# Repeated slots of stacked queries and keys copied inside the stack; the first layer's bias made early, in tiles not yet used

### What does this kernel compute?

```python
x = L0_attn_x
xn = _layernorm(x, axis=-1)
x = x + _L0_attn_ref(xn, ...) + _L0_ffn_ref(xn, ...)
xn = _layernorm(x, axis=-1)
x = x + _L1_attn_ref(xn, ...) + _L1_ffn_ref(xn, ...)
...
# the bias of _L0_attn_ref
causal = (k_pos[None, :] <= q_pos[:, None]).astype(jnp.float32)
dist_pol = (k_pos[None, :] - q_pos[:, None]) / float(MAX_SEQ_LEN) * causal
pol = jnp.clip(polarity_direction, -1.0, 1.0)
polarity_bias = pol[:, None, None] * dist_pol[None, :, :]
dist_gtp = jnp.maximum(q_pos[:, None] - k_pos[None, :], 0.0)
gamma = jnp.clip(gtp_gamma, 0.0001, None)
gtp = jnp.exp(-gamma[:, None, None] * dist_gtp[None, :, :]) * causal[None, :, :]
scores = scores + polarity_bias[None] + (1.0 - gtp[None]) * NEG
...
# the attention of width 16 (_mha in _L0_ffn_ref, and _L1_attn_ref)
scores = jnp.einsum('bhqd,bhkd->bhqk', q, k) / jnp.sqrt(jnp.float32(HD))
```

### Which lines change?

Of the six slots only the first with each part (high, middle, low) is now filled from `parts`, 12 copies of 128 KB. The others are copied inside `qs` or `ks`, five copies per sequence: slots 1, 2 and 4 of the queries and slot 5 of the keys with 16 rows of 16 KB each, slots 3 and 4 of the keys together with 32 rows. SyncE waits for the first copies to land before it issues these. Both layers do this, and the waits count 9 completions instead of 24 (the four copies of the low part and the five inside; the other first copies have semaphores of their own).

The bias is written in place in tiles of layer 0 that are not in use before the first frame (`qT`, `outT`), a tile per head. The causal factor is a distance of 1e9 added where the key is later than the query, so the exponential gives zero there and one multiplication falls away. ScalarE computes the exponentials at steps 1 and 31 of the prelude, VectorE the rest at steps 25, 40 and 67, and ScalarE issues the stores at steps 33, 52 and 77.

```diff
+STACKS = 9
...
-        ramp, ramp_pos, causal01, decay0, decay1 = (pts_all[:, T * k:T * (k + 1)] for k in range(5))
-        decay = [decay0, decay1]
+        ramp, ramp_pos, decay_at = (pts_all[:, T * k:T * (k + 1)] for k in range(3))
+        FAR = 1e9
+
+        def bias_of(h):
+            return qT[:, h, :] if h < PAIRS else outT[:, h - PAIRS, :]
...
                 dve.wait_ge(s.pol_loaded, 32)
                 nc.vector.tensor_scalar(ramp_pos, ramp, 0.0, None, ALU.max)
-                nc.vector.tensor_scalar(causal01, ramp, 0.0, None, ALU.is_ge)
+                nc.vector.tensor_scalar(decay_at, ramp, 0.0, FAR, ALU.is_lt, ALU.mult).then_inc(s.setup, 1)
                 nc.vector.tensor_scalar(gamma[:, :], gamma[:, :], 1e-4, -1.0, ALU.max, ALU.mult)
                 nc.vector.tensor_scalar(pol[:, :], pol[:, :], -1.0, 1.0, ALU.max, ALU.min).then_inc(s.setup, 1)
-                dve.wait_ge(s.setup, 13)
+                dve.wait_ge(s.setup, 14)
+                nc.vector.tensor_tensor(decay_at, decay_at, ramp_pos, ALU.add).then_inc(s.setup, 1)
                 nc.vector.tensor_scalar(pol[:, :], pol[:, :], -ROOT / T, None, ALU.mult).then_inc(s.setup, 1)
...
-                        pe.wait_ge(s.stacked, 16 * 24 * (b + 1))
+                        pe.wait_ge(s.stacked, 16 * STACKS * (b + 1))
...
-                def make_bias():
-                    for h in range(HQ):
-                        d = decay[h % 2]
+                def make_bias(first, last):
+                    for h in range(first, last):
+                        d = bias_of(h)
                         dve.wait_ge(s.decayed, h + 1)
-                        nc.vector.tensor_tensor(d, d, causal01, ALU.mult).then_inc(s.bias_made, 1)
-                        dve.wait_ge(s.bias_made, 3 * h + 1)
                         nc.vector.tensor_scalar(d, d, -1.0, -NEG * ROOT, ALU.add, ALU.mult).then_inc(s.bias_made, 1)
-                        dve.wait_ge(s.bias_made, 3 * h + 2)
-                        if h > 3:
-                            dve.wait_ge(s.bias_kept[h // 2 % 2], 16 * (h // 4))
-                        nc.vector.scalar_tensor_tensor(bias[:, h // 2 % 2, h % 2, :], ramp_pos, pol[:, h:h + 1], d, ALU.mult, ALU.add).then_inc(s.bias_made, 1)
+                    for h in range(first, last):
+                        d = bias_of(h)
+                        dve.wait_ge(s.bias_made, first + last)
+                        nc.vector.scalar_tensor_tensor(d, ramp_pos, pol[:, h:h + 1], d, ALU.mult, ALU.add).then_inc(s.bias_made, 1)
 
                 def row_max(u):
...
-                        if m == 0 and b == 0:
-                            for k in range(2):
-                                dve.wait_ge(s.bias_kept[k], 16 * (PAIRS // 2))
...
-                    if n == -1:
-                        make_bias()
+                    if c == 0:
+                        if r == 25:
+                            make_bias(0, 6)
+                        if r == 40:
+                            make_bias(6, 12)
+                        if r == 67:
+                            make_bias(12, 16)
...
             def _(act):
 
-                def decays():
-
-                    def keep(g):
-                        act.wait_ge(s.bias_made, 6 * (g + 1))
-                        nc.scalar.dma_start(bias_d[g], bias[:, g % 2, :, :].rearrange("p i k -> p (i k)")).then_inc(s.bias_kept[g % 2], 16)
-
-                    for h in range(HQ):
-                        wait(act, s.bias_made, 3 * (h - 1))
-                        nc.scalar.activation(decay[h % 2], ramp_pos, ACT.Exp, scale=gamma[:, h:h + 1]).then_inc(s.decayed, 1)
-                        if h % 2 and h > 1:
-                            keep(h // 2 - 1)
-                    keep(PAIRS - 1)
+                def decays(first, last):
+                    for h in range(first, last):
+                        nc.scalar.activation(bias_of(h), decay_at, ACT.Exp, scale=gamma[:, h:h + 1]).then_inc(s.decayed, 1)
+
+                def keep(first, last):
+                    for g in range(first, last):
+                        tile = qT[:, 2 * g:2 * g + 2, :] if g < PAIRS // 2 else outT[:, 2 * g - PAIRS:2 * g - PAIRS + 2, :]
+                        act.wait_ge(s.bias_made, 12 * (g // 3 + 1) if g < 6 else 2 * HQ)
+                        nc.scalar.dma_start(bias_d[g], tile.rearrange("p i k -> p (i k)")).then_inc(s.bias_kept, 16)
 
                 def place(q):
...
-                    if n == -1:
-                        decays()
+                    if c == 0:
+                        if r == 1:
+                            decays(0, HQ // 2)
+                        if r == 31:
+                            decays(HQ // 2, HQ)
+                        if r == 33:
+                            keep(0, 3)
+                        if r == 52:
+                            keep(3, 6)
+                        if r == 77:
+                            keep(6, 8)
                     if there(f):
...
-                def stack(c, side, part, slots):
+                def stack(c, side, part):
                     done = (s.high_done, s.mid_done, s.low_done)[part]
                     to, order = ((qs, QUERY), (ks, KEY))[side]
-                    for slot in slots:
-                        assert order[slot] == "hml"[part]
-                        for e in range(2):
-                            sp.wait_ge(done, 4 * c + 2 * side + e + 1)
-                            row = DS * slot + DS // 2 * e
-                            sp.dma_start(to[row:row + DS // 2, :, :], parts[2 * side + e][:, part, :]).then_inc(s.stacked, 16)
+                    for e in range(2):
+                        sp.wait_ge(done, 4 * c + 2 * side + e + 1)
+                        row = DS * order.index("hml"[part]) + DS // 2 * e
+                        sp.dma_start(to[row:row + DS // 2, :, :], parts[2 * side + e][:, part, :]).then_inc(s.stacked if part == 2 else s.first[side][part], 16)
+
+                def again(c, side, part, slot, slots):
+                    to, order = ((qs, QUERY), (ks, KEY))[side]
+                    at = order.index("hml"[part])
+                    assert order[at:at + slots] == order[slot:slot + slots]
+                    for k in range(slots):
+                        sp.wait_ge(s.first[side][part + k], 32 * (c + 1))
+                    sp.dma_start(to[DS * slot:DS * (slot + slots), :, :], to[DS * at:DS * (at + slots), :, :]).then_inc(s.stacked, 16)
 
                 def place_key(b):
                     w = work[1]
...
                         place_key(f)
+                        if f == 0:
+                            sp.wait_ge(s.bias_kept, 16 * PAIRS)
                         place_query(f, 1)
                         place_query(f, 2)
...
-                            for k in range(2):
-                                sp.wait_ge(s.bias_kept[k], 16 * (PAIRS // 2))
                         load_bias(f, 0)
...
-                        stack(c, 0, 0, (0, 1))
+                        stack(c, 0, 0)
                     if there(f):
                         load_bias(f, 2)
                     if there(c):
-                        stack(c, 0, 0, (2,))
-                        stack(c, 0, 1, (3,))
+                        stack(c, 0, 1)
+                        stack(c, 0, 2)
                     if there(f):
                         load_bias(f, 3)
                     if there(c):
-                        stack(c, 0, 1, (4,))
-                        stack(c, 0, 2, (5,))
+                        again(c, 0, 0, 1, 1)
+                        again(c, 0, 0, 2, 1)
+                        again(c, 0, 1, 4, 1)
                     if there(f):
                         load_bias(f, 4)
                         place_query(f, 4)
                     if there(c):
-                        stack(c, 1, 0, (0, 3))
+                        stack(c, 1, 0)
                     if there(f):
                         load_bias(f, 5)
                     if there(c):
-                        stack(c, 1, 0, (5,))
-                        stack(c, 1, 1, (1,))
+                        stack(c, 1, 1)
+                        stack(c, 1, 2)
                     if there(f):
                         load_bias(f, 6)
                     if there(c):
-                        stack(c, 1, 1, (4,))
-                        stack(c, 1, 2, (2,))
+                        again(c, 1, 0, 3, 2)
+                        again(c, 1, 0, 5, 1)
                     if there(f):
                         load_bias(f, 7)
...
-                        for slot in range(6):
-                            if order[slot] == "hml"[part]:
-                                row = DS * slot + DS // 2 * e
-                                sp.dma_start(to[c % 2][row:row + DS // 2, :, :], parts[2 * side + e][:, part, :]).then_inc(s.stacked[c % 2], 16)
+                        row = DS * order.index("hml"[part]) + DS // 2 * e
```

(39 more changed lines are left out.)

### What does the profiler show before the change?

How to read it: one execution, slowest core, us unless ns; L and a number is a source line. 1 busy time by engine, 2 the same in 40 slices (tenths; PEclk the granted TensorE clock), 3 DMA queues, 4 the chain that set the end, 5 groups by cost and what they waited for, 6 DMA issues and landing times. The chain is left out here.

```text
span 4472.5 us, 105750 instructions
## 1 busy us (share of the span) xinstructions
PE 3949.0 (88%) x37596; PEld 2580.4 (58%) x37596; DVE 2916.6 (65%) x8580; ACT 2582.7 (58%) x6209; POOL 2591.0 (58%) x4110
## 2 busy tenths in 40 slices
PE   2899899999999999999999999829499999999999
PEld 1555555555555555555555556526266666666666
DVE  3665666665666656656666656562377777878786
ACT  2556556566565565565565665502166767777776
POOL 2567577586585675675765865625354545555452
PEclk7999999999999999999999999959799999999999
DMA  4334234243243233342432432123333343434341
GB/s 109 69 74 91 65 93 84 60 103 73 72 89 73 72 86 73 85 91 60 98 77 67 95 75 73 48 92 59 48 52 59 49 62 49 62 50 60 56 54 24
DMA packets 215158, 317.07 MB, mean 71 GB/s; under 512 B 22192, under 2 KB 161776, under 8 KB 212592
## 3 DMA queue, kind: packets, MB, share of 16 engines
q1 hardware_dynamic: 209520, 300.88, 32.8%
q0 software_dynamic: 3968, 5.25, 0.7%
q10 hardware_dynamic: 1152, 4.19, 0.2%
HBM read 126.66 MB, written 32.59 MB: 36 GB/s over the span
## 5 line engine op out<-in xcount | busy, mean ns | idle before, releaser
L1380 POOL TENSOR_SCALAR l_prob_wo<-l_prob_wo,l_recip_g 128x128 f32<-128x128 f32 (+3 forms) x1024 | 1097.8, 1089 | 232.3 <-DVE l_recip_g L966 231.7
L1820 DVE TENSOR_REDUCE l_neg_max<-l_bank 128x1 f32<-128x512 f32 x1024 | 681.0, 684 | 288.0 <-PE l_bank L1659 287.0
L1946 ACT ACTIVATE l_pts<-l_bank 128x512 f32<-128x512 f32 x1024 | 593.4, 597 | 310.1 <-PE l_bank L1674 301.4
L960 DVE CUSTOM_DVE_ANT_0 l_prob_wo<-l_bank,l_bias 128x128 f32<-128x128 f32 (+3 forms) x1024 | 477.1, 485 | 412.4 <-PE l_bank L683 388.5
L1219 ACT ACTIVATE l_prob_wo<-l_prob_wo,l_neg_max_g 128x128 f32<-128x128 f32 (+3 forms) x1024 | 571.0, 559 | 294.4 <-DVE l_neg_max_g L960 291.3
L947 DVE CUSTOM_DVE_ANT_0 l_bank<-l_bank,l_mask 128x128 f32<-128x128 f32 (+3 forms) x1024 | 502.9, 499 | 354.8 <-PE l_bank L632 347.1
L1211 ACT ACTIVATE l_pts<-l_bank 128x128 f32<-128x128 f32 (+3 forms) x1024 | 438.4, 437 | 451.3 <-PE l_bank L650 435.2
L694 PE MATMUL l_bank<-ident,l_prob_wo 128*128 128x128 f32 x2560 | 432.7, 283 | 95.4 <-POOL l_prob_wo L1380 43.4
L694 PEld LDWEIGHTS l_bank<-ident,l_prob_wo 128*128 128x128 f32 x2560 | 287.9, 141 | 335.8 <-POOL l_prob_wo L1380 191.5
L1659 PE MATMUL l_bank<-next_ks,l_qs 96*128 96x512 bf16 x1024 | 394.9, 386 | 60.0 <-DMA next_ks<-l_parts 30.5
L1368 POOL CAST l_max_parts<-l_neg_max 128x4 bf16<-128x4 f32 x256 | 49.9, 195 | 631.1 <-DVE l_neg_max L947 630.8
(11 more groups left out here) (261 smaller groups left out, 8083.7 us busy)
## 6 DMA issues: line engine op xcount, KB each, us to landing
l_bias<-bias SPq DMA_DIRECT2D x128, 512.0 KB, 4.4
l_qs<-l_parts SPq DMA_DIRECT2D x384, 128.0 KB
l_ks<-l_parts SPq DMA_DIRECT2D x192, 128.0 KB
next_ks<-l_parts SPq DMA_DIRECT2D x192, 128.0 KB
l_x<-in_x SPq DMA_DIRECT2D x32, 512.0 KB, 4.6
l_kT<-l_bias SPq DMA_DIRECT2D x128, 128.0 KB, 3.3
l_qT<-l_arena SPq DMA_DIRECT2D x128, 128.0 KB, 3.3
l_qT<-l_bias SPq DMA_DIRECT2D x128, 128.0 KB, 3.0
```

The source lines that it names most:

```text
L960: nc.vector.tensor_tensor_reduce(prob[qt][:, i, :], G4[v % 4][:, 0:w], bias[:, g % 2, i, T - w:T], -1.0 / ROOT, 3.0e38, ALU.add, ALU.min, ...
L1380: nc.gpsimd.tensor_scalar(prob[qt][:, i, :], prob[qt][:, i, :], recip_g[:, k:k + 1], None, ALU.mult).then_inc(s.g_scaled, 1)
L1820: nc.vector.tensor_reduce(neg_max[:, n % (2 * UNITS):n % (2 * UNITS) + 1], S[n % SB][:, :], AX.X, ALU.max, negate=True).then_inc(s.max_rea ...
L1946: nc.scalar.activation(pts[:, q % 2, u % H, :, :], TB[u % 2][:, :].rearrange("p (j q) -> p j q", j=NT), ACT.Exp, scale=DS ** -0.5).then_in ...
```

### How long did it take before?

| what | before |
|---|---|
| time, median of 3 (us) | 4479.95 |
| profiled execution: its time, its span (us) | 4474.58, 4472.5 |
| PE, DVE, ACT, POOL busy, share of the span | 88%, 65%, 58%, 58% |
| the copies' queue (q1): packets, MB, share of 16 DMA engines | 209520, 300.88, 32.8% |
| layer 0's first frames, from the first score on (110 to 260 us): PE busy | 133.18 of 150 us |
| layer 0, 260 to 2850 us: PE busy | 2378.30 of 2590 us |
| layer 1, 3240 to 4472 us: PE busy | 1182.87 of 1232 us |
| 60 to 110 us: PE busy, granted clock | 5.18 of 50 us, 0.51 |
| 3190 to 3240 us: PE busy, granted clock | 17.75 of 50 us, 0.68 |

### Did it help?

Faster: a run takes 1.0% less time than it did.

The changed kernel takes 4433.91 us (median of 4 runs, 4432.02 to 4434.44) against 4479.95 us before (4475.49 to 4480.38). The ratio is 0.9896, with a 95% interval from 0.988 to 0.9911: 46 us less. The profiled execution's span went from 4472.5 to 4432.3 us, 40.2 us less; what follows divides up those 40.2.

The account below looks back on a forecast made before the run. The prediction took both layers' starts as bound by the first stack's copies, with the bias then holding VectorE in layer 0. It summed 26 + 15 = 41 us off 4480 to 4439 us, between 4420 and 4458.

Parts of the forecast that it names:

- the two starts: Starts of layers 0 and 1, where every engine waits for the first stack: 26 + 15 = 41 us off.
- two terms taken as zero: Steady state after the starts: next sequence's stack is copied well ahead of its use, so nothing was expected there.
- Layer 0's start: Layer 0's first row maximum: stack complete near 81 and bias no longer holding it, 107.25 - 81 = 26 us off.
- the forecast had given it 12 us: Layer 0's start: VectorE's bias held 12 us after the first score at 95.1, until 107.25.
- When the stack would be complete: Layer 0's start: stack complete near 81 us, 39 us from 42.4, instead of 95.1.
- the sum: Copies at a start: 12 small 26 us, five large 9 us, two waits of some 2 us; 39 us.
- gaps only: Layer 0's prelude: the bias moves into gaps of VectorE and ScalarE before 60 us, no longer holding the row maximum.
- A packet costs much the same whatever its size: Stack copies: 0.129 us per small packet, 0.149 for nearly four times the bytes, so 16 KB row copies far cheaper.
- about 9 us for five copies: Both starts: the five large copies that replace small ones were estimated at 9 us in all.
- Layer 1's start: Layer 1, first copy to first score: 39 us instead of 53.6 for 24 copies, 15 us off.
- In steady state I expect nothing: After the starts, the next sequence's stack is copied well ahead of its use, so no change.
- The other side: Copies of 16 or 32 rows at 25 GB/s: each start 34 us longer, 4536 us; slower by over 0.2%: 0.03.

### Why was the prediction right, and where its reasons were not?

The forecast was 4439 us (4420 to 4458); measured were 4433.91 us against 4479.95. The total held because the two starts were sized about right (41 us forecast, 37.5 measured) and because two terms taken as zero nearly cancelled, which was luck.

**The main cause** of the gain is that both layers start earlier, because the copies inside the stack use nearly all DMA engines and the bias no longer holds VectorE, and that layer 1 also runs on with fewer stalls. In the profiled executions layer 0's first row maximum came 22.8 us earlier (107.25 to 84.42), layer 1's start, from its first load to its first score, took 14.7 us less (74.8 to 60.1), and layer 1 from its first score to its last 12.9 us less (1219.8 to 1206.9); layer 0's long stage gave 15.1 us back. With the new copies in layer 1 alone the kernel took 4447.46 us against 4485.82, with the bias alone 4463.06 us, and with the new copies in both layers but the bias as before 4448.73 us.

**Layer 0's start**, forecast at 26 us: 22.8 measured. (With the new copies in layer 1 alone this start, though untouched, came 4.1 us later than before, so its sizes carry a few microseconds.) Its parts are not additive. The bias alone moved the first row maximum to 89.3 us, the stack alone to 99.7, both to 84.4; the bias is the larger part, and the forecast had given it 12 us. It does two things. VectorE is free when the first score is there. And even with all 24 small copies the stack was complete at 89.0 instead of 95.1, probably because the 4.19 MB of bias stores leave earlier.

**When the stack would be complete**, forecast near 81: 84.1. The first copy was issued at 44.1 instead of 42.4, and from it to the complete stack 40.0 us passed where the sum had 39. Two things are missing in the sum. One is the bias stores: they fill about 179 us of engine time between 37 and 73 us, 118 of it, or 7.4 us of all 16 engines, after the first copy. The other is that the bias did not move into gaps only: at step 40 of the prelude six heads of it held VectorE for 11.9 us, and GpSimd's first rotation of the keys began 6.4 us later. First before, then the changed kernel:

```profile
50.01 1.27 POOL L1392 TENSOR_TENSOR l_arena<-l_arena 128x512 f32<-128x512 f32 x1 [2.66 <-DVE l_arena L1012]
```

```profile
56.38 2.31 POOL L1407 TENSOR_TENSOR l_arena<-l_arena 128x512 f32<-128x512 f32 x1 [6.40 <-DVE l_arena L1014]
```

Making these six heads later let the keys' first copies land 2.6 us earlier, but the last two copies then took 11.9 us instead of 7.0 beside stores that were later too, and the stack was complete 2.2 us later. That run moves both, so it prices neither alone.

**"A packet costs much the same whatever its size"** is the step that failed, though its result (about 9 us for five copies, put down without a working) was near. A 16 KB packet took 1.77 us where a 1 KB packet took 0.127. It was read off two queues of which one stored to DRAM in 4 KB packets (0.149 us a packet there, the tiny ones included), and carried over to copies within the chip. Moving as many bytes in larger packets saved little engine time (440 to 363 us on that queue). The copies became fast mostly because they use all engines: at layer 1's start 0.57 of 16 were busy with 8-row copies, 0.97 with copies between 16 or 32 rows, 1.7 times as many, while the bytes in a microsecond rose 2.3 times. Five of these hold 96 packets of 1.77 us, 170 us of engine time, 10.6 us over 16 engines. The trace of before shows it: a constant DMA share of 0.57 from 3199 to 3210 us, while the engines waited for those copies.

**Layer 1's start**, forecast at 15 us: 14.7. From the first copy to the first score 38.8 us passed, forecast at 39, where it had been 53.6.

**"In steady state I expect nothing"** failed twice. In layer 1 the old copies beside the running frames cost TensorE five stalls of 1.65 to 2.2 us, 9.3 us in all, and more half clock (13.8 instead of 4.7 us). Putting the old copies back for layer 1's sequences 1 to 15 alone brought stalls of up to 2.8 us and a stage of 1220.7 us back, and the time to 4443.62 us, against 4430.05 on the same chip with the new copies in all of layer 1 and the old ones in layer 0's later sequences. Over eight profiles that stage took 1219.8 to 1222.7 us with the old copies there and 1206.3 to 1206.9 with the new. What TensorE waits for there is no semaphore. That it is the loading of its instructions is inferred: in each of the five stalls a 16 KB packet of an instruction queue ended some 1.6 to 1.9 us before the stall did. The Trainium skill, page "Runtime: NRT & Kernel Launch", section "Instruction fetch mechanics", says that an engine's sequencer fetches its program in 16 KiB blocks over a DMA queue of its own and that this is mostly hidden. The trace agrees: the stage has 119 such packets in both kernels, and five of them with a stall beside the old copies, one beside the new. How the old copies delay a fetch, by a queue or otherwise, no run isolates.

In layer 0 the stage from the first row maximum to the wide attention's last score grew by 15.1 us, with 29 us more at half clock. All four profiled kernels with the old copies in layer 0's later sequences had 119 to 132 us at half clock there, all four with the new ones 152 to 161. Putting the old copies back there alone gave 7.3 of the 15.1 us in the profile and a time of 4430.05 us. But four executions of one kernel, the one with six heads of bias made later, had spans from 4426.1 to 4440.6 us at granted clocks from 0.964 down to 0.959, an estimated 45 us of half clock apart, as much as the groups of kernels differ by. So the cost is the clock's; whether the new copies cause it stays open.

**The other side**, that copies between only 16 or 32 rows would crawl at 25 GB/s and make the kernel slower, did not come: at layer 1's start 145 GB/s moved while copies inside the stack and a load ran, with all but 3% of the engines' time used.

### What carries over to other kernels?

Where everything waits for a few DMAs, read the DMA share of that stretch: 0.57 meant here that the shape of the transfer, not only its bytes, set the time, and copies between 16 or 32 rows on both sides used the rest. Count every other transfer that runs in the same stretch: bias stores issued later cost this kernel more than earlier ones. Work moved into a gap of one engine can hold up what another is waiting for, so look at who waits for that engine next. Take "nothing changes in steady state" as a term with a size: check it by comparing stages of equal work, since gains and losses of 13 to 15 us hid behind a total that fitted. And before a difference of clock is put down to a change, compare several executions of one kernel.

### What did the runs show that was not expected?

- Within the chip a 16 KB packet took 1.77 us and a 1 KB packet 0.109 to 0.127 us: 8.0 to 9.4 GB/s per engine either way. (At layer 1's start, with small copies alone, a 1 KB packet took 0.145 us, 7.0 GB/s.) A 4 KB packet of the bias stores to DRAM took 0.175 us, 23 GB/s.
- VectorE slows down beside GpSimd: the same 12 operations took 6.2 us alone and 11.9 us beside GpSimd's rotations, and a rotation of 1.27 us took up to 2.31. Single operations of 0.42 us took 1.37 to 1.49 us there.
- TensorE's short half-clock stretches in layer 0 start at the same places of the frame in every kernel, the first and the last frame apart; only how often they occur differs, and with it the frame, from 173 to 179 us.
